# Moving VectorE's feed-forward products to the head of the slot

**Trace summary.** How to read it: one execution, slowest core, us unless ns; L and a number is a source line. 1 busy time by engine, 2 the same in 40 slices (tenths; PEclk the granted TensorE clock), 3 DMA queues, 4 the chain that set the end, 5 groups by cost and what they waited for, 6 DMA issues and landing times.

```text
span 4097.3 us, 52164 instructions; the slowest of 8 cores (4077.1 to 4097.3 us)
## 1 busy us (share of the span) xinstructions
PE 3214.9 (78%) x16979; PEld 1456.5 (36%) x17280; DVE 2808.3 (69%) x3300; ACT 1933.4 (47%) x2385; POOL 113.1 (3%) x231
## 2 busy tenths in 40 slices
PE   2222222355799999989999999899999999999996
PEld 1111111122344444434444444344444444444443
DVE  6999999545588887788888877888888843221002
ACT  4555555323466655556666555556665522222100
POOL 1111010001000000000000000000000000000000
PEclk9999997687899999999999999999999999999998
DMA  9999999979633343444333333443333345444443
GB/s 118 112 113 112 110 110 123 126 141 132 146 129 127 122 134 133 152 139 136 125 124 129 124 134 134 144 155 124 128 124 121 137 142 203 164 151 152 150 148 144
DMA packets 139370, 550.40 MB, mean 134 GB/s; under 512 B 17064, under 2 KB 17088, under 8 KB 135904
## 3 DMA queue, kind: packets, MB, share of 16 engines
q1 hardware_dynamic: 128016, 436.34, 30.9%
q0 software_dynamic: 11088, 110.70, 23.7%
HBM read 632.44 MB, written 125.83 MB: 185 GB/s over the span
## 4 chain that ended last, share of the span: by engine, by line
PE 38%; DVE 28%; issue 20%; ACT 7%; DMA 3%; another core or an unknown queue 3%; DVEq 1%; ACTq 0%; POOL 0%; SPq 0%; POOLq 0%
PE fps L317 21%; PE fps L297 14%; DVE es_sb L603 9%; DVE zs_sb L614 6%; DVE zs_sb L611 6%; ACT e_sb L433 4%; DVE es_sb L632 2%; DMA w_sb<-wc 2%; ACT m_sb L447 2%; DVE es_sb L634 1%; PE cps L356 1%; DVE xn_sb L685 1%; PE sps L399 1%; PE qps L375 1%
## 5 line engine op out<-in xcount | busy, mean ns | idle before, releaser
L297 PE MATMUL fps<-xn_sb,w_sb 128*128 128x512 bf16 x7991 | 1832.8, 386 | 291.2 <-DMA w_sb<-wc 153.7
L297 PEld LDWEIGHTS fps<-xn_sb,w_sb 128*128 128x128 bf16 x8192 | 796.3, 99 | 1253.2 <-issue 368.6
L544 ACT ACTIVATE es_sb<-es_sb 128x4096 bf16<-128x4096 bf16 x256 | 925.5, 3615 | 327.2 <-DVE es_sb L603 326.9
L317 PE MATMUL fps<-gated_sb,w_sb 128*128 128x512 bf16 x3997 | 896.0, 380 | 13.4 <-DVE gated_sb L652 6.0
L632 DVE TENSOR_TENSOR es_sb<-es_sb,u_sb 128x4096 bf16<-128x4096 bf16 x256 | 586.8, 2292 | 26.6
L603 DVE TENSOR_TENSOR es_sb<-q_sb,kd_sb 128x4096 bf16<-128x4096 bf16 x256 | 585.1, 2285 | 0.9 <-issue 0.9
L317 PEld LDWEIGHTS fps<-gated_sb,w_sb 128*128 128x128 bf16 x4096 | 395.5, 98 | 477.5 <-issue 13.7
L356 PE MATMUL cps<-es_sb,wout_sb 128*64 128x512 bf16 x1024 | 189.4, 453 | 478.0 <-DVE es_sb L634 410.7
L641 DVE TENSOR_TENSOR m_sb<-m_sb,fps 128x512 bf16<-128x512 bf16 x256 | 175.7, 686 | 559.4 <-ACT m_sb L447 559.3
L614 DVE TENSOR_TENSOR zs_sb<-zs_sb 128x1024 bf16<-128x1024 bf16 (+2 forms) x768 | 360.9, 470 | 82.8 <-DVE zs_sb L611 2.4
L433 ACT ACTIVATE rz_sb<-zf_sb 128x128 bf16<-128x128 bf16 x256 | 78.8, 308 | 654.3 <-DVE zf_sb L619 654.1
(11 more groups left out here) (58 smaller groups left out, 1402.3 us busy)
## 6 DMA issues: line engine op xcount, KB each, us to landing
w_sb<-wc SPq DMA_DIRECT2D x768, 512.0 KB, 3.2
wc<-wgH POOLq DMA_DIRECT2D x64, 512.0 KB, 38.1
wc<-wuH POOLq DMA_DIRECT2D x64, 512.0 KB, 38.2
wc<-wdH POOLq DMA_DIRECT2D x64, 512.0 KB, 39.4
yT<-gated_sb SPq DMA_DIRECT2D x16, 1024.0 KB, 6.3
xs_sb<-xH POOLq DMA_DIRECT2D x32, 256.0 KB, 5.4
x2w<-xs_sb SPq DMA_DIRECT2D x32, 256.0 KB, 4.2
gated_sb<-x2w SPq DMA_DIRECT2D x4, 2048.0 KB, 11.8
```

The source lines that it names most:

```text
L297: mm = t.matmul(out=fps[(i + 2) % 4].ap(), lhsT=w_sb[n % RING].ap()[:, ft * 128:(ft + 1) * 128], rhs=xn2_sb[w % 2].ap()[:, ft * W:(ft + 1) ...
L317: mm = t.matmul(out=fps[2 + dt % 2].ap(), lhsT=w_sb[n % RING].ap()[:, sh * 128:(sh + 1) * 128], rhs=gated[:, h * W:(h + 1) * W], start=(h ...
L544: a.activation(out=es, in_=es, func=AF.Exp, scale=0.125).then_inc(sem["exp_done"], 1)
```

**Old kernel.**

| | before |
|---|---|
| time, median of 3 runs | 4110.43 us (4098.27 to 4454.55) |
| profiled execution: its time, its span on the slowest core | 4099.14 us, 4097.3 us |
| TensorE matmul busy | 3214.9 us, 78% |
| VectorE busy | 2808.3 us, 69% |
| ScalarE busy | 1933.4 us, 47% |
| chain that ended last | PE 38%, VectorE 28%, issue 20%, ScalarE 7%, DMA 3% |
| 1900 to 2400 us: PE, VectorE, ScalarE busy | 468.6, 425.4, 301.1 us of 500 |

**Computes.**

```python
xc = x.reshape(N, Ls, 32, 64)
qkv = jnp.einsum('nlck,cki->nlci', xc, Wqkv) + bqkv
q, k, v = jnp.split(qkv, 3, axis=-1)
scores = jnp.einsum('nlcd,nled->nldce', q, k) / 64 ** 0.5
attn = jax.nn.softmax(scores, axis=-1)
ctx = jnp.einsum('nldcm,nlcd->nldm', attn, v).transpose(0, 1, 3, 2)
attn_out = jnp.einsum('nlck,ko->nlco', ctx, Wout) + bout
...
gated = jax.nn.silu(x @ w_gate.T) * (x @ w_up.T)     # 2048 -> 8192
ffn_out = gated @ w_down.T                           # 8192 -> 2048
...
x = x + _layernorm(attn(_layernorm(x)))
x = x + _layernorm(ffn(_layernorm(x)))
```

**Patch.** VectorE's products of the groups of slot g-1 that slot g-1 itself did not do (positions 1 and 2 of up, position 2 of gate) move from behind the scores to the head of slot g. Nothing else is changed.

```diff
             for g in range(FIRST, END):
                 s, k = divmod(g, STEPS)
                 w, m = divmod(g - G0, WSLOTS)
+                for p, ww, i in groups_of(g - 1):
+                    if i < GU and i % 2 == 1 and p >= 1:
+                        up_half(ww, i)
+                    elif i < GU and i % 2 == 0 and p == 2:
+                        gate_half(ww, i)
                 if 0 <= g - 1 < NG:
                     sum_z(g - 1)
                 if 0 <= g < NG:
                     scores(g)
...
                 if 1 <= w <= NW and m == 1:
                     variance4(w - 1)
-                for p, ww, i in groups_of(g - 1):
-                    if i < GU and i % 2 == 1 and p >= 1:
-                        up_half(ww, i)
-                    elif i < GU and i % 2 == 0 and p == 2:
-                        gate_half(ww, i)
                 if 0 <= g - 1 < NG:
                     weigh(g - 1)
```

**Outcome.** Run time went up by 4.5%.

| | before | after |
|---|---|---|
| time, median | 4104.43 us | 4288.05 us (4287.4 to 4288.3, 4 runs) |
| ratio to before, 95% interval | | 1.0452 [1.043, 1.0474] |
| slowest core's span in the profile | 4097.3 us | 4286.4 us |
| VectorE busy | 2808.3 us | 2819.3 us |
| ScalarE busy | 1933.4 us | 1933.8 us |

A forecast was written before the change was run, and what follows sets the result against it. The prediction took a loop between VectorE and ScalarE as the bound: 57 pairs of slots at 3.1 us make 177 us, of which 170 us was kept, added to the time before. It predicted 4275 us, range 4200 to 4325.

The forecast's parts named there:

- The bound, two engines in turn: Slots shared by attention and gate and up: a VectorE–ScalarE loop sets the pace, not either engine alone; turns 11.93 us apart.
- The price of a pair of slots, 3.1 us: Between gate product and sum tree: about 0.6 us after an odd slot, 2.5 us after an even one with its second logistic.
- the slots that "hide the cost": About 14 slots until 1060 us, some 20 us each while weights arrive, were to hide the cost, leaving 57 pairs.
- The cut from 177 to 170 us for slots that wait for TensorE: Over the 57 pairs left, 177 us was lowered to 170 us since a few slots wait for TensorE.
- The total: Whole kernel: 170 us kept as the added time, predicted 4275 us; slower by over 2% given 0.88.
- The other side, TensorE setting the pace: TensorE sets the pace, takes back 99 us of waits for up products, about 4020 us; faster by over 2% given 0.04.

**Why the prediction was nearly right.**

The main cause of the 4.5%: in the slots with gate and up, VectorE and ScalarE take turns in a loop (scores, exponential, logistic, gate product, sum tree, scores), and the change put up to two products and a wait for a second logistic into that loop, where they had run beside the exponential. From one sum tree to the next most even slots now take 14.41 us in place of 11.95 us, and odd ones 14.56 us in place of 13.97 us (medians of slots 84 to 112, the first with gate and up that no longer wait for weights). Over the 113 such slots this made 167.8 us of the 189.9 us by which attention ends later.

- **The bound, two engines in turn: right.** The prediction said that neither engine alone but the loop between them sets the pace. VectorE's busy time hardly changed (2808.3 and 2819.3 us), ScalarE's neither (1933.4 and 1933.8 us), yet the kernel takes 184 us longer. With the gate product alone moved, 0.69 us of work, the even turn grew to the same 14.41 us, 1.78 us of it idle for the second logistic. With the products put behind the sum tree but still ahead of the scores, the wait was gone and the kernel still took 3.0% longer than before, so the delay that counts is that of the scores.
- **The price of a pair of slots, 3.1 us: right.** An even slot was forecast to pay 2.5 us for the wait and the second gate product, an odd one 0.6 us for an up product. 43 of 57 even slots pay 2.5 us and 40 of 56 odd ones 0.6 us; with the rest the means are 2.30 and 0.66 us, and a pair pays 167.8 / 56.5 = 2.97 us.
- **The term that failed: the slots that "hide the cost".** The first 14 slots with feed-forward were taken to last some 20 us each while weights arrive, and to pay nothing. They pay 15.3 us. The 20 us was a mean over two kinds of slot. Eight of the 14 (74 to 79, 82 and 83) took 11.9 to 14.8 us before, the loop's own pace, and pay 12.3 us. The first, slot 70, pays 6.1 us, as VectorE now waits in it for a second logistic, ahead of which ScalarE stands idle 3.60 us for TensorE. Only five (71 to 73, 80 and 81) really wait, 19.0 to 79.4 us each, and they give back just 3.2 us of the 18.4 us. One reason why they hide so little: the weight copies and the loads of x are issued by GpSimd in one order, and a load waits until VectorE has normalised an older block. The timeline of GpSimd before:
```profile
941.99 0.56 POOL L199 DMA_DIRECT2D xs_sb<-xH  x1 [105.96 <-DVE xn_sb L688]
942.55 3.85 POOL L215 DMA_DIRECT2D wc<-wdH  x8
```
  and after:
```profile
955.01 0.56 POOL L199 DMA_DIRECT2D xs_sb<-xH  x1 [122.25 <-DVE xn_sb L688]
955.57 3.88 POOL L215 DMA_DIRECT2D wc<-wdH  x8
```
  Eight weight copies start 13 us later, behind a load that waits 16 us longer for a slower attention, and the sum tree of slot 81, the last slot that waits, starts 12 us later. That the late copies are why the wait does not end at its old time is argued from the two traces; no run took the load out of the copies' way.
- **The cut from 177 to 170 us for slots that wait for TensorE: right in size, by luck.** The 113 slots took 167.8 us more, but not for the reason given. Those that pay less than 2.5 us are mostly the last of each stretch (112, 176 and 240, which have no second gate product and pay 0.9 us) and four (136, 138, 200 and 202) in which VectorE does its last layer norm between the first gate product and the moved ones, while the second logistic is made; they pay 1.2 us. Slots that wait for TensorE pay more, not less: the first of each later window, 134 and 198, pays 6.0 and 5.7 us.
- **The total: 14 us short.** The forecast of 170 us put nothing down for the 15.3 us of the first slots and the 11.7 us of slots 134 and 198; against that, the remaining slots, most of them down projections, took 5.1 us less. By the medians the whole is 4288.05 - 4104.43 = 184 us.
- **The other side, TensorE setting the pace: rightly held unlikely.** The way to a faster kernel that the prediction named was that TensorE, getting its buffers back earlier, takes back 99 us of waits for up products. It did get them back: those waits are gone from TensorE's waits between 1000 and 3000 us. Nothing came of it. With only the up products moved, which cuts these waits to 2.0 us, the kernel took 4184.6 us against 4098.5 us. With only the gate product moved they grew to 174.8 us, and odd turns stayed at 13.97 us. Nor does TensorE's granted clock explain the loss: in the profiled execution of the kernel before, two cores at a mean of 0.884 and 0.969 took 4092.2 and 4094.5 us.
- **The parts do not add.** Up products alone cost 86 us, the gate product alone about 156 us, both 184 us. In the whole change the up product of an even slot falls into the wait for the second logistic, where it is free; alone it adds about 0.9 us to the turn (12.84 in place of 11.93 us).

The Trainium skill, Perfetto Trace Analysis, section Identifying the Most-Contended Engine, has one improve the engine with the highest occupancy first; for TensorE it does not take matmul busy time as the measure of the headroom. With TensorE left out, VectorE is the one here, with 425.4 of the 500 us from 1900 to 2400 us. This trace agrees only in part: VectorE's busy time hardly changed and the time grew by 4.5%, so occupancy did not show the loss. The Trainium skill, Perfetto Trace Analysis, section Optimization Strategy, has one look at the gaps of that engine and at what ends them. This trace agrees: the 1.34 us of idle time ahead of VectorE's gate product, ended by ScalarE, is the row that tells of the loop.

**What to carry to other kernels.**

Where two engines hand work to each other once per slot, time a whole turn (start of one operation to its next start) and sort each operation by whether it stands on the turn or beside it; a product of 0.69 us moved onto the turn cost 2.5 us here, because it brought its own input's wait along. TensorE, busy for 468.6 of 500 us, did not set the pace here, as the slower turns came from the other two engines. Before a stretch is counted as slack, look at its slots one by one: a mean of 20 us hid slots at 12 us that pay in full, and the waits in it gave back only 3.2 us, most likely because the engine that issues the transfers waits in the same order for the loop that is being slowed.

**What the runs showed of the hardware that was not expected.**

- Behind a VectorE product of 0.68 to 0.69 us the next operation started 0.60 us after the product's start where it waits for nothing of the product (2013.87 to 2014.47 us after the change; 2023.45 to 2024.05 us with the products behind the sum tree), and 0.85 to 0.87 us after it where it waits for the product's semaphore (2025.81 to 2026.66 us after the change; 2034.18 to 2035.05 us with the up products alone moved). The Trainium skill, VectorE: DVE Perf Modes, section The DRAIN you can't avoid, reports that eight copies with a semaphore after each took as long as with one after the last only. This case shows a cost where the next operation waits for that semaphore: about 0.25 us each time.
- On ScalarE the copy of 0.58 us between two logistics cost 0.28 us (the logistics' ends 2.47 us apart with it and 2.19 us without). Without the copy the second logistic starts 0.09 us after the first has ended (2021.71 to 2021.80 us); the copy itself starts 0.09 us before that end (2025.61 against 2025.70 us after the change), so part of it lies in time that was lost anyway.
